# Filter stage of a fused attention and filter kernel: later first wait of a batch, reordered splits and statistics, fewer constant products

## The edit

Six things change. The wait for the last `t1_low` of the batch before moves from ahead of `up_columns` of step 0 to ahead of `up_rows` of step 0, which lies between the products of `down_rows`. On ScalarE in step 1, `remainder_high` goes ahead of `down_high` of the last pair. On VectorE, `down_low` of the four pairs moves from steps 3, 5, 7 and 1 to steps 4, 6, 0 (of the next batch) and 2, so `remainder_low` has no `down_low` ahead of it in step 1. The two `c_stats` of a batch move from steps 4 and 7 to step 7 together (in the last batch but one from even to odd steps), and the first of a later `group_stats` from step 0 to step 1. At the start of the stage, the product with the early statistics is issued ahead of the wait for the late ones, with 8 constant products behind it, and the 26 constant products behind the average become 14.

```diff
--- before.py
+++ after.py
@@ -702,8 +702,8 @@
                             act.activation(yr[:, par, :], o_ps[0:RR, 0:UP], ACT.Prelu, scale=UPGAIN * GAIN, alpha=SLOPE,
                                            bias=bias_r[:, bass.ds((u % CPB) * NBAT + j, 1)]).then_inc(s_yr, 1)
                         if i == 1 and before(1):
+                            remainder_high(g - 1, o_ps)
                             down_high(g - 1, 3)
-                            remainder_high(g - 1, o_ps)
                         if i > 1 and i % 2:
                             down_high(g, i // 2 - 1)
                         first = not before(1)
@@ -1088,12 +1088,15 @@
                         if after(1) and late:
                             t1_low(g + 1, i, 1 - par, 6, lambda: next_means(q, True))
                         if i == 1 and before(1):
-                            down_low(g - 1, 3)
                             remainder_low(g - 1, o_ps)
+                        if before(1) and i in (0, 2):
+                            down_low(g - 1, 2 + i // 2)
+                        if i in (4, 6):
+                            down_low(g, i // 2 - 2)
+                        if i == IMG - 1 and not after(1):
+                            down_low(g, 2)
                         if before(1) and i in (3, 5):
                             add_out(g - 1, j - 1, i // 4, o_ps)
-                        if i > 1 and i % 2:
-                            down_low(g, i // 2 - 1)
                         if group and i in (0, 1):
                             next_stats(q, i, False)
                         if first and i < 2:
@@ -1102,14 +1105,16 @@
                             next_variance(q, i - 4)
                         if group and i == 7:
                             next_scales(q)
-                        if par == 0 and after(4) and i in ((2, 4, 5, 6) if first else (0, 2, 4, 6)):
-                            last = group_stats(j // 2 + 2, (2, 4, 5, 6).index(i) if first else i // 2)
+                        when = (2, 4, 5, 6) if first else (1, 2, 4, 6)
+                        if par == 0 and after(4) and i in when:
+                            last = group_stats(j // 2 + 2, when.index(i))
                             if i == 6:
                                 last.then_inc(s_st1, 1)
-                        if more and after(2) and i in (4, 7):
+                        if more and after(2) and i == IMG - 1:
                             dve.wait_ge(s_xc[par], 16 * (XCH // 2 * (u + 1) + j // 2 + 1))
-                            c_stats(2 * j + i // 7)
-                        if more and after(1) and not after(2) and i % 2 == 0:
+                            c_stats(2 * j)
+                            c_stats(2 * j + 1)
+                        if more and after(1) and not after(2) and i % 2:
                             dve.wait_ge(s_xc[i // 4], 16 * XCH // 2 * (u + 2))
                             c_stats(2 * j + i // 2)
                         if more and not after(1):
@@ -1265,9 +1270,12 @@
 
                 keep_busy(10)
                 pe.wait_ge(s_gna, u + 1)
+                pe.wait_ge(s_zs, NBLK * (u + 1) + ZCREDIT)
+                mm(tiny[:, 0:2], avg_a[:], mva[:, 0, :], True, False)
+                keep_busy(8)
                 pe.wait_ge(s_gn1, GROUPS * u + 1)
-                means(tiny[:, 0:2], 0, True)
-                keep_busy(26)
+                mm(tiny[:, 0:2], avg_b[:], mvh[:, 0, :], False, True).then_inc(s_gn1p, 1)
+                keep_busy(14)
 
                 def first_rows(g, i):
                     if i % HALF == 0:
@@ -1279,8 +1287,7 @@
 
                     if i % HALF == 0:
                         pe.wait_ge(s_xn, 2 * g + i // HALF + 1)
-                    if i:
-                        pe.wait_ge(s_t1, IMG * g + i)
+                    pe.wait_ge(s_t1, IMG * g + i)
                     if first:
                         first()
                     o, high, low = s1_ps[:, 0:UP], xn_2[:, par, 0, i, :], xn_2[:, par, 1, i, :]
@@ -1364,8 +1371,6 @@
                         if first and i == 0:
                             pe.wait_ge(s_t1, IMG * g + 2)
                             up_columns(g, i, par)
-                        if i == 0:
-                            pe.wait_ge(s_t1, IMG * (g + 1))
                         between = ()
                         if after(1):
                             q = 1 if first else j // 2 + 2
```

## The program it belongs to

```python
x = x + _L0_conv_ref(_gn(x), Wa, ba, Wb, bb, Wv, bv)   # attention
x = x + _L1_conv_ref(_gn(x), bias, up_filter, down_filter)

def _L1_conv_ref(x, bias, up_filter, down_filter):
    y = _upfirdn2d_sep(x, up_filter, UP, 1, PADDING, float(UP * UP))
    y = y + bias[None, :, None, None]
    y = jnp.where(y >= 0, y, y * SLOPE) * GAIN
    y = jnp.clip(y, -CLAMP, CLAMP)
    return _upfirdn2d_sep(y, down_filter, 1, DOWN, (0, 0, 0, 0), 1.0)
```

## Where the time went without the edit

| what | value |
| --- | --- |
| time, median of 3 runs | 14357.67 us (14353.88 to 14361.22) |
| profiled execution: time, span | 14358.22 us, 14356.5 us |
| PE (TensorE) busy | 13503.8 us, 94% |
| ACT (ScalarE) busy | 11121.4 us, 77% |
| POOL (GpSimd) busy | 9729.7 us, 68% |
| DVE (VectorE) busy | 9540.1 us, 66% |
| chain that ended last | PE 65%, DVE 18%, ACT 11%, issue 6% |
| granted TensorE clock, mean | 0.996 of full speed |

### Profiler output for the unedited kernel

How to read it: one execution, slowest core, us unless ns; L and a number is a source line. 1 busy time by engine, 2 the same in 40 slices (tenths; PEclk the granted TensorE clock), 3 DMA queues, 4 the chain that set the end, 5 groups by cost and what they waited for, 6 DMA issues and landing times.

```text
span 14356.5 us, 399601 instructions
## 1 busy us (share of the span) xinstructions
PE 13503.8 (94%) x158336; PEld 11965.0 (83%) x158688; DVE 9540.1 (66%) x23485; ACT 11121.4 (77%) x20736; POOL 9729.7 (68%) x16823
## 2 busy tenths in 40 slices
PE   7999999999999999999999999999999999999999
PEld 6888888888888888888888888888888888888888
DVE  6666666666666666666666666666666666666665
ACT  6777777777777777777777877777777777777777
POOL 5666666666666676666766667666676666766667
PEclk9999999999999999999999999999999999999999
DMA  3234222343223432234322343223432234322242
GB/s 90 77 101 108 77 74 76 99 108 81 75 75 95 108 84 75 75 92 108 90 73 75 87 108 93 74 75 86 105 97 75 74 83 105 102 73 75 78 105 58
DMA packets 1998658, 1242.80 MB, mean 87 GB/s; under 512 B 79748, under 2 KB 1931140, under 8 KB 1996804
## 3 DMA queue, kind: packets, MB, share of 16 engines
q1 hardware_dynamic: 1996804, 1217.21, 32.6%
HBM read 570.85 MB, written 268.44 MB: 58 GB/s over the span
## 4 chain that ended last, share of the span: by engine, by line
PE 65%; DVE 18%; ACT 11%; issue 6%; SPq 0%; DMA 0%; POOL 0%; DVEq 0%; POOLq 0%
PE ps L1145 64%; DVE nblk L870 4%; ACT t L664 4%; DVE t L1046 3%; ACT yb L696 3%; DVE z L1052 2%; DVE nrun L874 2%; DVE srun L858 2%; ACT z L679 2%; DVE mrun L859 2%; ACT xn L669 1%; DVE pt L864 1%; DVE bexp L877 1%; ACT yr L702 1%; PE ps L1197 0%
## 5 line engine op out<-in xcount | busy, mean ns | idle before, releaser
L1145 PE MATMUL ps<-dn_t,yb 128*128 128x64 f32 (+1 forms) x32768 | 5057.5, 255 | 0.0
L1145 PEld LDWEIGHTS ps<-dn_t,yb 128*128 128x128 f32 x32768 | 4701.4, 191 | 18.4 <-issue 14.8
L494 POOL TENSOR_SCALAR yb<-yb 128x532 f32<-128x532 f32 x4096 | 2587.1, 632 | 1761.9 <-ACT yb L696 1740.9
L1046 DVE TENSOR_TENSOR t<-ps,t 128x266 f16<-128x266 f32 x4096 | 1752.5, 432 | 2698.9 <-ACT t L664 2595.8
L1145 PE MATMUL ps<-up,xn 128*128 128x266 f16 x12288 | 3275.1, 278 | 50.8 <-DVE t L1046 11.2
L664 ACT ACTIVATE t<-ps 128x266 f16<-128x266 f32 x4096 | 1589.1, 393 | 2099.9 <-PE ps L1145 2044.0
L696 ACT ACTIVATE yb<-ps,bias_b 128x532 f32<-128x532 f32 x4096 | 2860.4, 699 | 56.9 <-PE ps L1145 51.9
L1145 PE MATMUL ps<-up_a,t 128*128 128x138 f16 x15360 | 2030.1, 223 | 310.4 <-DVE t L1046 309.5
L1052 DVE TENSOR_TENSOR z<-ps,z 128x512 f16<-128x512 f32 x2048 | 1416.5, 692 | 943.1 <-ACT z L679 898.3
L1145 PE MATMUL ps<-up_b,p 128*128 128x138 f16 x15360 | 2023.3, 223 | 0.0
L1145 PEld LDWEIGHTS ps<-up,xn 128*128 128x128 f16 x12288 | 1724.8, 141 | 228.6 <-DVE t L1046 125.5
(11 more groups left out here) (168 smaller groups left out, 27876.5 us busy)
## 6 DMA issues: line engine op xcount, KB each, us to landing
xc<-in_x SPq DMA_DIRECT2D x512, 512.0 KB, 4.7
xh<-in_x SPq DMA_DIRECT2D x480, 512.0 KB, 5.7
p<-t SPq DMA_DIRECT2D x1920, 128.0 KB, 2.5
out<-xh SPq DMA_DIRECT2D x480, 512.0 KB, 3.2
t<-t SPq DMA_DIRECT2D x960, 128.0 KB, 2.5
xn<-in_x SPq DMA_DIRECT2D x64, 512.0 KB, 5.1
xh<-in_x SPq DMA_DIRECT2D x64, 256.0 KB, 3.0
out<-xh SPq DMA_DIRECT2D x64, 256.0 KB, 2.6
```

What stands on the lines that cost most here:

```text
L494: nc.gpsimd.tensor_scalar(v, v, CLAMP, -CLAMP, ALU.min, ALU.max).then_inc(s_yc, 1)
L1046: nc.vector.tensor_tensor(t1[:, par, 1, i, :], ps[:, bank, 0:UP], t1[:, par, 0, i, :], ALU.subtract).then_inc(s_t1, 1)
L1145: return nc.tensor.matmul(o, l, r, start=start, stop=stop, skip_group_check=share)
```

## A guess before measuring

The prediction took TensorE to set the pace in the filter stage, its idle time falling in a few fixed places. It summed 14357.7 - 285 - 120 - 40 - 50 + 35 = 13898 us, between 13830 and 14020 us.

## Measured

Faster: a run takes 2.7% less time than it did.

The changed kernel takes 13966.44 us (median of 4 runs, 13961.09 to 13967.25), against 14355.77 us before: a ratio of 0.9729, 95% interval 0.9712 to 0.9746, so 389 us less. The profiled execution has a span of 13963.9 us and a mean granted clock of 0.999.

What follows compares the result with a forecast made beforehand.

Steps and rivals of the forecast that it cites:

- the moved wait: Batch start, ahead of the columns-up products: columns-up and first rows-down pair cover nearly all of a 309.5 us wait, 285 us gained.
- the remainder's order: Columns-down of step 2: the remainder's low part comes over half a microsecond earlier, against a 130.9 us wait, 120 us gained.
- the start of the stage: Stage start: with 14 constant products instead of 26, the rows-up start about 1.3 us earlier in 32 units, 40 us gained.
- The statistics and z's low parts: z's low parts leave steps where they delayed rows-up splits, 50 us gained; two statistics together in step 7, about 35 us lost.

## Afterwards

### Why the total was right and its largest term was not

The change took 389 us off 14356 us (ratio 0.9729, 0.9712 to 0.9746). The prediction was 13898 us, in a range of 13830 to 14020 us, and 13966 us lies in it. The direction and the places of the gains were right. That the total held is in part luck: the moved wait gave about 119 us less than predicted and the remainder's order 92 us more, the start of the stage gave 14 us more, and the rest, predicted at 15 us gained, came out as some 40 us lost.

**The main cause is the remainder's order together with the moved wait, and the order is the larger part.** A split takes a result of TensorE out of PSUM: ScalarE writes its high part and VectorE then its low part. Putting only the remainder's split ahead of the last pair's, on ScalarE and VectorE in step 1, gained 212 us in the kernel before (14359.6 to 14147.3 us). Moving only the first wait of a batch in the kernel before gained 94.5 us. With everything else of the change in place the moved wait gained 166.5 us. The stage's start alone gained 54 us. These make 212 + 166 + 54 = 432 us; the rest of the new order (the pairs' splits and the statistics) cost the difference to 389 us, some 40 us. For that the three gains are taken to add up, though they were measured in different surroundings: the start lies in a stretch of its own, but neither it nor the remainder's order was taken out of the changed kernel.

**The moved wait (predicted 285 us, measured 166.5 us: the step that failed).** The prediction read the wait of 309.5 us ahead of the columns-up products of a batch's step 0 and took nearly all of it as gained, since the columns-up and a rows-down pair cover it. They do cover it: from start to start the gap at the batch's start fell from 0.94 us,

```profile
4830.26 0.30 PE L1145 MATMUL ps<-dr,xb 80*128 80x10 f16 x6
4831.20 0.30 PE L1145 MATMUL ps<-up_a,t 128*128 128x138 f16 x2 [0.65 <-DVE t L1046]
```

to 0.15 us in the changed kernel:

```profile
4692.82 0.30 PE L1150 MATMUL ps<-dr,xb 80*128 80x10 f16 x6
...
4692.97 0.28 PE L1150 MATMUL ps<-up_a,t 128*128 128x138 f16 x2
```

Two things were left out.

- The same low part is still needed by the rows-up product of step 0, which in the kernel before starts 0.72 us after the columns-up (4831.20 to 4831.92). In the changed kernel that product starts 0.39 us after the rows-down pair ahead of it instead of 0.22 us:

```profile
4701.33 0.38 PE L1150 MATMUL ps<-dn_t,yb 128*128 128x64 f32 x2
...
4701.72 0.27 PE L1150 MATMUL ps<-up,xn 128*128 128x266 f16 x1
```

  By these rows a batch gains 0.79 less 0.17, about 0.62 us. Where VectorE has no scales to compute, 0.63 us is measured (the time from one batch to the next fell from 16.92 to 16.29 us). For such batches the prediction's 285 us in 480 batches, 0.59 us each, was about right.
- TensorE comes sooner to the next image's low part, in step 1, and VectorE's queue must have come there too. With the old order on VectorE the distance from the rows-down pair to the rows-up product of step 1 grew from 0.22 to 0.50 us in one kind of batch and, in the batches in which VectorE computes the next group's scales, from 0.37 us (4746.77 to 4747.14) to 1.01 us (4340.84 to 4341.85 with the moved wait alone). With the new order it stayed at 0.22 us in the one kind and grew from 0.56 us,

```profile
4706.07 0.38 PE L1150 MATMUL ps<-dn_t,yb 128*128 128x64 f32 x2
4706.63 0.29 PE L1150 MATMUL ps<-up,xn 128*128 128x266 f16 x1 [0.17 <-DVE t L1046]
```

  in the changed kernel with the wait in its old place, to 1.18 us behind the scales (4251.76 to 4252.94 in the changed kernel). These 0.62 us take back the whole gain of such a batch, whose time stayed at 17.10 and 17.09 us. The trace counts 186 of them. At 0.63 us in the other 294 the moved wait would give 185 us, an estimate; 166.5 us was measured, and the 19 us between were not traced. Time was given back only where what stood between VectorE's two low parts was shorter than the time between TensorE's two demands.

**The remainder's order (predicted 120 us, measured 212 us).** The mechanism was right: the wait of 130.9 us went to 1.0 us. The size was off since it was taken from the idle column. Start to start the wait was 0.48 us in the place looked at, where the idle column has 0.31 us. The duration of a matmul in the profile runs to a modelled end, and in a stream the next one starts long before it: 14 constant products of 266 columns take 1.75 us together, so one starts about every 0.11 us, while a rows-up product of the same width has a mean duration of 0.28 us. By the Trainium skill, "TensorE: Matmul & The Clock Gate", section "Single matmul latency", a lone bf16 product that fills the array takes about (398 + N)/2.4 ns at the full clock, which gives an estimate of 277 ns for 266 columns. The profile has 278 ns for the mean rows-up product; as it models that end, this agrees with the page without being a measurement of its own.

**The statistics and z's low parts (predicted 50 us gained, 35 us lost).** The two statistics together in step 7 cost 109 us in the changed kernel: with them put back into two steps it took 13857.67 us instead of 13966.44 us. The prediction saw them stand together, but not that in 6 of the 16 batches of a unit the scales come first, with a 0.83 us wait for ScalarE's square root: scales, 1.29 us of statistics and a 0.43 us split do not fit into the about 2 us between two rows-up images. With the wait in its old place they still cost 63 us (14070.3 to 14132.9 us). What z's low parts gained by leaving the odd steps is then 23 us by difference (14359.6 to 14070.3 us is 289 us, less 212 and 54), which is no more than the uncertainty of the runs. With the wait moved they matter more: from the moved wait alone (14263.2 us) to the changed kernel with the statistics apart (13857.7 us) there are 405.5 us, of which 212 are the remainder's and 54 the start's. The 140 us left belong to the pairs' splits, together with whatever the parts gain by each other; they were not run apart.

**The start of the stage (predicted 40 us, measured 54 us).** The cause was right: TensorE worked off constant products while the normalised rows were ready. With this part put alone into the kernel before, 1.67 us were gained in each of 32 units. The wait behind the normalised half accounts for 1.36 us of them: the rows-up start 0.06 us after that half is written instead of 1.42 us, as predicted (1.3 us). The term was too small because the half itself comes earlier. The early statistics' product no longer stands behind the wait for the late ones, so the average is read 0.47 us after the last statistic is done instead of 0.76 us, 0.29 us earlier. Before and after:

```profile
4254.87 0.22 DVE L986 SCALAR_TENSOR_TENSOR mvh<-mvh 128x1 f32<-128x1 f32 x1
...
4255.85 0.16 DVE L989 TENSOR_SCALAR nm<-ps 128x2 f32<-128x2 f32 x1 [0.76 <-PE ps L1145]
```

```profile
4578.39 0.22 DVE L986 SCALAR_TENSOR_TENSOR mvh<-mvh 128x1 f32<-128x1 f32 x1
...
4579.08 0.16 DVE L989 TENSOR_SCALAR nm<-ps 128x2 f32<-128x2 f32 x1 [0.47 <-PE ps L1150]
```

The 0.18 us that the prediction took for one constant product was also a mean over two clocks. Windows of the kernel before (stretch, length, busy time of PE, PEld, DVE, ACT and POOL, granted clock, DMA share, GB/s):

```profile
4252.50:4255.20 2.70, 0.00 (x0) 0.00 (x0) 2.52 (x9) 0.00 (x0) 0.00 (x0) 1.00 0.00 0
4255.20:4258.50 3.30, 3.26 (x23) 2.62 (x24) 2.25 (x9) 1.53 (x3) 0.00 (x0) 0.76 0.00 0
4258.50:4260.20 1.70, 1.70 (x9) 1.16 (x8) 1.46 (x3) 0.99 (x2) 0.00 (x0) 0.50 0.00 0
```

and of the changed kernel at the same place:

```profile
4577.30:4578.60 1.30, 0.00 (x0) 0.00 (x0) 1.23 (x8) 0.00 (x0) 0.00 (x0) 1.00 0.00 0
4578.60:4580.70 2.10, 1.99 (x16) 1.51 (x16) 1.29 (x8) 0.50 (x2) 0.00 (x0) 1.00 0.00 0
4580.70:4582.10 1.40, 0.01 (x1) 0.02 (x2) 1.34 (x4) 1.40 (x3) 0.00 (x0) 1.00 0.00 0
```

Before, TensorE idled for 2.7 us while the last statistics were made, and then the granted clock fell to 0.50 of full speed (1.2 GHz) while the constant products ran. With the 8 products put into that wait the idle stretch is 1.3 us, the clock stays at 1.00 (2.4 GHz), and 14 constant products take 1.75 us, where 26 took 4.75 us. The Trainium skill, "TensorE: Matmul & The Clock Gate", section "What's actually happening", says that the clock has a throttled and a full level and that activity releases the throttle; the trace agrees with these two levels, 0.50 and 1.00. The mean granted clock of the whole run rose from 0.996 to 0.999 and 1.000 in the runs of the start alone. How much of the 1.36 us is the clock and how much the count of products was not run apart. At one start every 0.11 us, 26 products from 4255.68 us on would end at about 4258.8 us, when the half is written; by this estimate the full clock alone would have removed most of the 1.42 us.

### What to carry to other kernels

A wait that is moved later is worth at most the time until the next demand on the same producer, so follow the producer's queue to its next delivery, and give the batches with extra work in that queue a sum of their own. Putting the short split that releases TensorE ahead of a long one that does not cost two swapped pairs of lines and gained 1.5%, more than the moved wait brought in this change. Statistics and other work that nobody waits for are to be spread over steps, above all away from a step in which the same engine already waits for another.

### What the runs showed of the hardware that was not expected

The idle time in brackets understates what a wait costs TensorE: 0.31 us in brackets was 0.48 us from start to start, and 130.9 us in all was worth 212 us. Waits of 0.2 to 0.3 us behind a pair of float32 products appear in no idle column at all. Compare the start-to-start distance of the same two products in a disturbed and in an undisturbed step.

After 2.7 us without a product at the start of the stage the granted clock fell to 0.50 while TensorE was already busy again; after two idle stretches of 1.3 and 1.4 us at the same place it stayed at 1.00.
